# Expert weights spread to the partitions by single-pass fp32 products instead of bfloat16 ones

## The chip, the core and the metric

The kernel runs on one core of a Trainium2 chip. The metric is device time in microseconds: the median of several executions, 1898.24 us for the kernel before (three runs, 1897.74 to 1903.37). Its engines are PE (TensorE, with its weight loads listed apart as PEld), DVE (VectorE), ACT (ScalarE), POOL (GpSimd) and SP, which here only issues DMAs. Each works through its own queue in order; semaphores tie them together.

## What is computed

An attention layer and a mixture of experts, each added to its input and layer-normed, on 16 sequences of 512 tokens of width 128. Attention is gated and linear, with 8 heads; it isn't touched by the change apart from its last microseconds. What matters is the mixture in the feed-forward layer:

```python
h = x @ lin0_w + lin0_b
h = (silu(h @ w1 + b1)) * (h @ w2 + b2)
scores = softmax(h @ gate_w.T)                 # 8 routed experts
topv, topi = top_k(scores, 4); topv /= topv.sum()
combine = zeros(t, 8); combine[t, topi] = topv
yexp[e] = (silu(h @ exp_w1[e]) * (h @ exp_w3[e])) @ exp_w2[e]
routed = sum_e combine[:, e] * yexp[e]
shared = (silu(h @ sh_w1) * (h @ sh_w3)) @ sh_w2   # as wide as two experts
h = routed + shared
# then lin1 and a second swiglu
```

## The kernel before, in words

The program is written out by hand, engine by engine, and unrolled over the sequences. First the weights are read, folded and split in two fp32 halves each; then comes the attention stage for all 16 sequences (64 pairs of heads, one slot each), whose normed output stays on the chip; then the feed-forward stage for all 16.

In the feed-forward stage features lie on the partitions and the 512 tokens of a sequence in the free dimension. A product in full precision is three single-pass fp32 products (high by high, low by high, high by low; `three_passes`, L532 to L534). One sequence n runs through ten slots e = 0 to 9: the two halves of the shared expert (e = 0, 1), then the eight routed ones. In each slot PE issues `up` (two groups of three products, g and u), `down` of the expert three slots earlier (three products), for e of 2 and more one `spread_weights`, and at certain slots extras that belong to the sequences before and after: the transposes of the next input and of the routing weights (e = 0, 1), the next head (e = 2), the tail of the sequence before (products at e = 3, transposes at e = 4), and the gate products of the next sequence (e = 6, plain fp32).

`spread_weights` (L842 to L849) puts one expert's routing weight, which differs by token, on all 128 partitions, so that DVE can multiply the hidden values by it. The routing weights are held as three bfloat16 parts of eight experts, 24 rows by 512 tokens (`comb_t`); the stationary table `spread` has 24 rows by 128 columns per expert, with ones in the three rows of that expert. The product goes to the one bank `cb_ps`, which is free again when DVE has done the slot before (`v_gu`).

DVE multiplies per slot SiLU(g) by u (L1522, or L1527 for the shared halves) and the result by the spread weights (L1525). Then it does the extras: layer norm of the sequence before in slots 4 and 5 (L1288 to L1312, of which `mean` is L1301), logits of the next in slot 6, its ranking in slot 7 (L1480 to L1487) and its choice in slot 8 (L1493 to L1512). ACT takes SiLU of g (L1125), the high half of the gated values one slot behind (L1132), the exponential (L1119, with a table load before and after) and the head's and tail's SiLU. POOL takes the low half of the gated values (L500) and the power of the layer norm (L480).

Two of PE's waits matter. `up` may write its u bank only when DVE has done the expert two slots earlier (L838), which for e = 1 is the last of the sequence before; and a spread waits for DVE's product of the slot before.

`spread` is a buffer of its own. POOL fills it at the start of the kernel, in `pool_setup`, by a memset and three selects, between those of other constants; `CONST_POOL` counts these for PE and DVE.

Of the kernel before, what the change touches and what calls it, by code (L numbers as in the profile page):

```python
# [5 lines left out]
def gated_linear_attention_and_moe_block(  # L6
# [49 lines left out]
    f32r = mybir.dt.float32r  # L56
    bf16 = mybir.dt.bfloat16
    i32 = mybir.dt.int32
    ALU = mybir.AluOpType
    ACT = mybir.ActivationFunctionType  # L60
    AX = mybir.AxisListType

    B, T, D = x.shape
    H = Wq.shape[1] // D
    C = 128
    NC = T // C
    HP = 2
    NP = H // HP
# [17 lines left out]
    with ctx:  # L86
        def sb(name, shape, dt=fp32):
            return ctx.enter_context(nc.sbuf_tensor(name, shape, dt))

        def sem(name):  # L90
            return ctx.enter_context(nc.semaphore(name))
# [9 lines left out]
        ew_raw = sb("ew_raw", [128, 3, NE * FH])  # L101
        ew1_raw, ew3_raw, ew2_raw = (ew_raw[:, i, :] for i in range(3))
        PARTS = 3
        spread = sb("spread", [PARTS * E, E, 128], bf16)
        eye_bf = sb("eye_bf", [128, 128], bf16)
        gate_rows = sb("gate_rows", [E, D])
        gate_t = sb("gate_t", [128, C])
# [61 lines left out]
        comb = sb("comb", [128, NC, E])  # L169
        comb_rest = sb("comb_rest", [128, NC, E])  # L170
        comb_parts = sb("comb_parts", [128, NC, PARTS, E], bf16)
        comb_t = sb("comb_t", [PARTS * E, T], bf16)
        lg = sb("lg", [128, NC, E])
        lmax = sb("lmax", [128, NC])
        ex = sb("ex", [128, NC, E])
# [33 lines left out]
        ident_done = sem("ident_done")  # L209
        const_pool = sem("const_pool")  # L210
        const_dve = sem("const_dve")
        fold_pe = sem("fold_pe")
        fold_sb = sem("fold_sb")
        fold_bias = sem("fold_bias")
# [73 lines left out]
        def expert(e):  # L288

            return (e - NS) % NE  # L290
# [120 lines left out]
        def pool_setup(pool):  # L411
            nc.gpsimd.memset(ident[:, :], 0.0).then_inc(ident_done, 1)
            pool.wait_ge(ident_done, 1)
            nc.gpsimd.affine_select(out=ident[:, :], in_=ident[:, :], compare_op=ALU.not_equal, fill=1.0,
                                    base=0, pattern=[[-1, 128]], channel_multiplier=1).then_inc(ident_done, 1)
            nc.gpsimd.memset(ones[:, :], 1.0).then_inc(const_pool, 1)
            nc.gpsimd.memset(ones_wide[:, :], 1.0).then_inc(const_pool, 1)
            nc.gpsimd.memset(mask_half[:, :, :], 1.0).then_inc(const_pool, 1)
            nc.gpsimd.memset(earlier[:, :, :], 1.0).then_inc(const_pool, 1)
            nc.gpsimd.memset(expo[:, :], -0.5).then_inc(const_pool, 1)  # L420
            nc.gpsimd.memset(gate_t[:, :], 0.0).then_inc(const_pool, 1)
            nc.gpsimd.memset(spread[:, :, :], 0.0).then_inc(const_pool, 1)
            pool.wait_ge(const_pool, 7)

            nc.gpsimd.affine_select(out=earlier[:, :, :], in_=earlier[:, :, :], compare_op=ALU.is_ge, fill=0.0,
                                    base=-1, pattern=[[1, E], [-1, E]], channel_multiplier=0).then_inc(const_pool, 1)

            for i, m in enumerate((2, 4, 8, 16)):
                view = mask_half[:, i, :].rearrange("p (n m) -> p n m", m=m)
                nc.gpsimd.affine_select(out=view, in_=view, compare_op=ALU.is_ge, fill=0.0,  # L430
                                        base=0, pattern=[[-2 * m, 64 // m], [0, m]], channel_multiplier=1).then_inc(const_pool, 1)

            for i in range(PARTS):
                pool.wait_ge(const_pool, 12 + i)
                nc.gpsimd.affine_select(out=spread[:, :, :], in_=spread[:, :, :], compare_op=ALU.not_equal, fill=1.0,
                                        base=-i * E, pattern=[[-1, E], [0, 128]], channel_multiplier=1).then_inc(const_pool, 1)
            for i, m in enumerate((2, 4, 8, 16)):
                view = mask_half[:, i, :].rearrange("p (n m) -> p n m", m=m)
                nc.gpsimd.affine_select(out=view, in_=view, compare_op=ALU.is_ge, fill=0.0,
                                        base=m - 1, pattern=[[2 * m, 64 // m], [0, m]], channel_multiplier=-1).then_inc(const_pool, 1)  # L440

        CONST_POOL = 19

        @block.gpsimd
        def _(pool):
            pool_setup(pool)
            for i in range(2):
                nc.gpsimd.memset(at_sb[i][:, :, :], 0.0).then_inc(at_zero, 1)

            def norms(par, P):  # L450

                await_count(pool, ss_full, P * 2)
                def low_square(n):
                    pool.wait_ge(sq_full, P * 4 + n + 1)
                    pool.wait_ge(sq_top, P * 4 + n + 1)
                    nc.gpsimd.tensor_tensor(sq_lo[:, n, :], sq_sb[:, n % 2, :], sq_hi[:, n, :], ALU.subtract).then_inc(sq_done, 1)  # L456

                def inverse_norms(i):

                    pool.wait_ge(ss_evac, P * 2 + i + 1)  # L460
                    nc.gpsimd.tensor_tensor(rn_sb[par][:, i, :, :].rearrange("p h c -> p (h c)"), ss_sb[:, i * G:(i + 1) * G],  # L461
                                            expo[:, 0:G], ALU.pow).then_inc(rn_done, 1)

                for n in range(2 * HP - 1):
                    low_square(n)
                inverse_norms(0)
                low_square(2 * HP - 1)

                await_count(pool, q1_done, (P - 1) * 3)
                await_count(pool, k_up, (P - 1) * 6)  # L470
                await_count(pool, q_up, (P - 1) * 6)
                await_count(pool, s_done, (P - 1) * HP * (NC - 1))
                block_product(pool, nc.gpsimd, par, P, 0)
                inverse_norms(1)
                block_product(pool, nc.gpsimd, par, P, 1)

            def ln_rstd(n):

                pool.wait_ge(ve_done, n + 1)
                nc.gpsimd.tensor_tensor(rstd[:, :], ve[:, :], expo[:, 0:NC], ALU.pow).then_inc(rstd_done, 1)  # L480

            def body(b, first=False, last=False):
                for p, P, has_prev, has_next in slots(b, first, last):
                    if has_next:
                        norms((p + 1) % 2, P + 1)
                    if p == 1 and not first:
                        ln_rstd(b - 1)

            norms(0, 0)
            body(0, first=True)  # L490
            for b in range(1, B - 1):
                body(b)
            body(B - 1, last=True)
            ln_rstd(B - 1)

            def low_gc(n, par, e):

                k = n * NE + e
                pool.wait_ge(a_gc, k + 1)
                nc.gpsimd.tensor_tensor(gc_part[1][(par * NE + e) % 4], gc[(par * NE + e) % 4], gc_part[0][(par * NE + e) % 4].bitcast(fp32), ALU.subtract).then_inc(p_gc, 1)  # L500

            def ffn(b, first=False):
                for par in range(2):
                    for e in range(NE):
                        low_gc(b + par, par, e)
                        if e == 4 and not (first and par == 0):
                            ln_rstd(B + b + par - 1)

            ffn(0, first=True)
            for i in range(1, B // 2):  # L510
                ffn(2 * i)
            ln_rstd(2 * B - 1)
# [3 lines left out]
        def _(pe):  # L516
# [325 lines left out]
            def spread_weights(n, e):  # L842

                if e == NS:
                    pe.wait_ge(a_ct, n + 1)
                    await_count(pe, v_gu, n * NE)
                else:
                    pe.wait_ge(v_gu, n * NE + e)
                nc.tensor.matmul(cb_ps[:, :], spread[:, expert(e), :], comb_t[:, :], start=True, stop=True).then_inc(f_cb, 1)  # L849

            def down(n, par, e):

# [84 lines left out]
        def _(act):  # L937
# [172 lines left out]
            def head_xt(n, par):  # L1110

                act.wait_ge(v_xt32, n + 1)
                await_count(act, f_u, (n - 1) * NE)
                nc.scalar.activation(xt_sb[par][0][:, :], xt32, ACT.Copy).then_inc(a_xt, 1)

            def exp_logits(n):
                act.wait_ge(v_lg, n + 1)
                await_count(act, v_comb, n)
                nc.scalar.activation(ex[:, :, :], lg[:, :, :], ACT.Exp).then_inc(a_ex, 1)  # L1119
# [7 lines left out]
            def high_gc(n, par, e):  # L1127
# [3 lines left out]
                await_count(act, f_down, k - 3)  # L1131
                nc.scalar.activation(gc_part[0][(par * NE + e) % 4], gc[(par * NE + e) % 4], ACT.Copy).then_inc(a_gc, 1)  # L1132

            def take_weights_t(n):
                act.wait_ge(f_ct, n + 1)
                nc.scalar.activation(comb_t[:, :], h0_ps[0:PARTS * E, :], ACT.Copy).then_inc(a_ct, 1)
# [42 lines left out]
            head_x(0)  # L1179
            head_z(0)  # L1180
            head_xt(0, 0)
            exp_logits(0)
            ffn(0, first=True)
            for i in range(1, B // 2 - 1):
# [429 lines left out]
```

## Time and profile before

| what | value |
|---|---|
| median of three runs | 1898.24 us (1897.74 to 1903.37) |
| the profiled execution, its own time | 1900.64 us |
| its span in the profile | 1898.9 us |
| instructions | 70377 |
| PE busy | 1721.5 us, 91% of the span |
| DVE busy | 1586.7 us, 84% |
| ACT busy | 1196.6 us, 63% |
| POOL busy | 938.3 us, 49% |
| spread products (L849) | 128, 24x512 bfloat16 |

A row of a timeline gives the start, the duration, the engine, the line, the operation and its tiles as out<-in, and in brackets how long the engine sat idle before it and what ended that. Tiles carry the names of the buffers of the attention stage where these are used again: `wg` is the split input of the experts, `wq` and `wk` the gated values, `v_sb` the gated values before their split, `bank` any PSUM bank. PE's products are pipelined, so a product's listed duration is longer than the step to the next; the step between starts is the measure. Weight loads (PEld) run beside products.

### The profile page before, as it was taken

Reading aid. Unit: us, or ns where it says so; the run is one execution under the profiler, and the core shown is the slowest. Engines: PE = TensorE matmul, PEld = TensorE weight load, DVE = VectorE, ACT = ScalarE, POOL = GpSimd, SP = SyncE. Lnnn points to the kernel's source line nnn. Section 1 sums busy time; section 2 is a strip of 40 time slices with the busy share of each in tenths; the row PEclk is TensorE's granted clock in tenths of the full one; section 3 lists DMA queues with packets and bytes.
Section 4 is the critical chain, followed back from the end, with each engine's and each line's share of the span. In section 5 each row is a group of like instructions: output and inputs, shape, how many; then the busy total and the mean of one; then the engine's idle time right before and its main releaser. Section 6 shows DMA issues by size and latency. Waiting matters only on the chain.

```text
span 1898.9 us, 70377 instructions
## 1 busy us (share of the span) xinstructions
PE 1721.5 (91%) x29575; PEld 1374.2 (72%) x29575; DVE 1586.7 (84%) x3391; ACT 1196.6 (63%) x2608; POOL 938.3 (49%) x731
## 2 busy tenths in 40 slices
PE   6998999989899998989999898999789999999997
PEld 4777777777777777777777777777656666666664
DVE  5988989898898889888898988889767777877785
ACT  6776666667666666666667676666455555555553
POOL 6455545545554555455545544555234444444443
PEclk9999999999999999999999999999989999999999
DMA  7000000000000000000000000000000000000000
GB/s 206 8 3 9 3 8 3 8 4 8 8 3 9 3 8 3 9 8 3 8 3 9 3 9 9 3 8 3 2 12 18 17 23 12 23 12 23 12 17 12
DMA packets 28615, 26.25 MB, mean 14 GB/s; under 512 B 1928, under 2 KB 23696, under 8 KB 28304
## 3 DMA queue, kind: packets, MB, share of 16 engines
q1 hardware_dynamic: 28304, 21.77, 3.9%
q8 instruction: 236, 3.87, 0.9%
q14 instruction: 75, 0.61, 0.1%
HBM read 13.38 MB, written 4.19 MB: 9 GB/s over the span
## 4 chain that ended last, share of the span: by engine, by line
PE 55%; DVE 23%; issue 10%; ACT 9%; POOL 3%; DMA 0%; DVEq 0%; POOLq 0%; ACTq 0%; SPq 0%
PE bank L532 8%; PE bank L534 7%; PE bank L533 7%; PE bank L674 5%; DVE k_sb L1236 5%; PE bank L622 5%; PE bank L664 5%; PE bank L581 3%; PE bank L619 3%; POOL sq_lo L456 3%; PE bank L607 2%; PE bank L638 2%; DVE s_sb L1274 2%; PE bank L571 2%; DVE tot_sb L320 2%
## 5 line engine op out<-in xcount | busy, mean ns | idle before, releaser
L456 POOL TENSOR_TENSOR sq_lo<-sq_sb,sq_hi 128x512 bf16<-128x512 f32 x256 | 331.6, 1296 | 448.8 <-ACT sq_hi L962 448.6
L1236 DVE TENSOR_TENSOR k_sb<-k_sb,tot_sb 128x512 f32<-128x512 f32 (+1 forms) x384 | 383.5, 999 | 3.1 <-PE bank L622 3.0
L1236 DVE TENSOR_TENSOR qq_sb<-qq_sb,tot_sb 128x512 f32<-128x512 f32 (+1 forms) x384 | 261.1, 680 | 140.8 <-PE bank L619 133.6
L461 POOL TENSOR_TENSOR rn_sb<-ss_sb,expo 128x8 f32<-128x8 f32 x128 | 220.8, 1725 | 107.8 <-DVE ss_sb L1281 107.8
L1009 ACT ACTIVATE at_sb<-diag_sb 32x256 f32<-32x256 f32 x256 | 106.0, 414 | 202.8 <-DVE diag_sb L1248 198.1
L984 ACT ACTIVATE v_sb<-bank,rn_sb 128x128 f32<-128x128 f32 x512 | 139.0, 383 | 60.0 <-PE bank L534 55.6
L500 POOL TENSOR_TENSOR wq_lo<-v_sb,wq_hi 128x512 fp32r<-128x512 f32 x80 | 103.7, 1297 | 145.8 <-ACT wq_hi L1132 145.8
L500 POOL TENSOR_TENSOR wk_lo<-v_sb,wk_hi 128x512 fp32r<-128x512 f32 x80 | 103.8, 1298 | 132.1 <-ACT wk_hi L1132 132.1
L664 PE MATMUL bank<-v_sb,at_sb 128*128 128x128 f32 x1024 | 150.5, 291 | 17.5 <-DVE res L1288 17.5
L619 PEld LDWEIGHTS bank<-qq_sb,k_sb 128*32 128x32 f32 x12288 | 124.6, 110 | 52.3 <-issue 38.9
L1125 ACT ACTIVATE sq_sb<-bank 128x512 f32<-128x512 f32 x160 | 95.6, 597 | 101.1 <-PE bank L534 99.6
L619 PE MATMUL bank<-qq_sb,k_sb 128*32 128x16 f32 x12288 | 141.3, 185 | 15.5 <-issue 10.7
L320 DVE TENSOR_TENSOR tot_sb<-tot_sb 128x128 f32<-128x128 f32 (+4 forms) x320 | 146.7, 459 | 4.4
L674 PE MATMUL bank<-s_sb,qq_sb 128*128 128x128 f32 x768 | 113.4, 284 | 38.4 <-DVE s_sb L1274 38.4
L532 PE MATMUL bank<-wg_hi,ew_hi 128*128 128x512 f32 x320 | 140.4, 439 | 6.6 <-DVE v_sb L1525 6.6
L664 PEld LDWEIGHTS bank<-v_sb,at_sb 128*128 128x128 f32 x1024 | 126.6, 194 | 22.5 <-issue 18.5
L973 ACT ACTIVATE a_sb<-bank 128x512 f32<-128x512 f32 x128 | 76.4, 598 | 98.0 <-PE bank L534 91.8
L622 PE MATMUL bank<-qq_sb,k_sb 128*32 128x32 f32 (+1 forms) x3072 | 119.0, 208 | 14.3 <-issue 12.4
L320 POOL TENSOR_TENSOR tot_sb<-a_sb 128x512 f32<-128x512 f32 x64 | 92.7, 1448 | 75.6 <-DVE s_sb L1274 67.3
L622 PEld LDWEIGHTS bank<-qq_sb,k_sb 128*32 128x32 f32 (+1 forms) x3072 | 104.0, 122 | 35.8 <-issue 29.3
L674 PEld LDWEIGHTS bank<-s_sb,qq_sb 128*128 128x128 f32 x768 | 96.0, 192 | 43.6 <-DVE s_sb L1274 42.9
L533 PE MATMUL bank<-wg_lo,ew_hi 128*128 128x512 f32 x320 | 126.5, 395 | 0.0
(204 smaller groups left out, 4726.6 us busy)
## 6 DMA issues: line engine op xcount, KB each, us to landing
x_nat<-in_L_attn_x_dram SPq DMA_DIRECT2D x16, 256.0 KB, 3.8
x_nat<-x_all SPq DMA_DIRECT2D x16, 256.0 KB, 2.5
out_dram<-k_sb SPq DMA_DIRECT2D x16, 256.0 KB, 2.3
ew_raw<-in_L_ffn_exp_w_dram SPq DMA_DIRECT2D x3, 512.0 KB, 5.7
qq_sb<-in_L_attn_Wq_dram SPq DMA_DIRECT2D x1, 512.0 KB, 4.0
qq_sb<-in_L_attn_Wk_dram SPq DMA_DIRECT2D x1, 512.0 KB, 6.2
k_sb<-in_L_attn_Wg_dram SPq DMA_DIRECT2D x1, 512.0 KB, 7.0
k_sb<-in_L_attn_Wv_dram SPq DMA_DIRECT2D x1, 512.0 KB
```

Of the source, the lines that this page charges most:

```text
L320: ops.tensor_tensor(tot(par, 2 * m), src[:, :, 0], src[:, :, 1], ALU.mult).then_inc(tot_pool if n < 2 else tot_done, 1)
L456: nc.gpsimd.tensor_tensor(sq_lo[:, n, :], sq_sb[:, n % 2, :], sq_hi[:, n, :], ALU.subtract).then_inc(sq_done, 1)
L461: nc.gpsimd.tensor_tensor(rn_sb[par][:, i, :, :].rearrange("p h c -> p (h c)"), ss_sb[:, i * G:(i + 1) * G], expo[:, 0:G], ALU.pow).then_i ...
L500: nc.gpsimd.tensor_tensor(gc_part[1][(par * NE + e) % 4], gc[(par * NE + e) % 4], gc_part[0][(par * NE + e) % 4].bitcast(fp32), ALU.subtra ...
L532: nc.tensor.matmul(out_ap, stat(0), mov(0), start=start, stop=False)
L533: nc.tensor.matmul(out_ap, stat(0), mov(1), start=False, stop=False)
L619: mm = nc.tensor.matmul(out[n * SB:(n + 1) * SB, g * HB:(g + 1) * HB], k_sb[par][:, left:left + SB], halves(qd_sb[par][:, left:left + SB], ...
L622: mm = nc.tensor.matmul(out[2 * m * n:2 * m * n + m, g * m:(g + 1) * m], k_sb[par][:, left:left + m], qd_sb[par][:, left + m:left + 2 * m] ...
L664: nc.tensor.matmul(y_ps[:, c * D:(c + 1) * D], at_sb[par][:, h * NC + c, :], v_sb[par][:, c, h * D:(h + 1) * D], start=p == 0 and h == 0 a ...
L674: mm = nc.tensor.matmul(y_ps[:, c * D:(c + 1) * D], qd_sb[par][:, lo:lo + C], s_sb[:, h, c - 1, :], start=False, stop=p == NP - 1 and h == ...
L984: last = nc.scalar.activation(v_sb[par][:, c, h * D:(h + 1) * D], pj[n][:, at:at + D], ACT.Copy, scale=rn_sb[par][:, 1, h, c:c + 1])
L1236: return nc.vector.tensor_tensor(view, view, by, ALU.mult)
```

## The change

The table is no longer a bfloat16 buffer of its own. It lies, as fp32 for single-pass products (f32r), in the second halves of the two parts of `wvo`, a weight of the attention stage whose first halves the feed-forward stage already uses. It is made by a memset and three selects on POOL in `tot_sb[0]`, another buffer of the attention stage, when all slots but the last of the attention stage are done with that buffer, and copied from there by two ACT copies of 24x512 that also convert it; they stand in ACT's queue ahead of the first sequence's exponential. `comb_t` becomes f32r, written by the same ACT copy. The memset and selects at the kernel's start go. PE waits once more before the first spread of each sequence. Count and shape of the spread products don't change.

```diff
-        spread = sb("spread", [PARTS * E, E, 128], bf16)
...
-        comb_t = sb("comb_t", [PARTS * E, T], bf16)
+        comb_t = sb("comb_t", [PARTS * E, T], f32r)
+        spread_raw = tot_sb[0][0:PARTS * E, :].rearrange("p (e i) -> p e i", e=E)
+        spread = [wvo[e // 4][0:PARTS * E, T + e % 4 * 128:T + e % 4 * 128 + 128] for e in range(E)]
...
-            nc.gpsimd.memset(spread[:, :, :], 0.0).then_inc(const_pool, 1)
-            pool.wait_ge(const_pool, 7)
+            pool.wait_ge(const_pool, 6)
...
-            for i in range(PARTS):
-                pool.wait_ge(const_pool, 12 + i)
-                nc.gpsimd.affine_select(out=spread[:, :, :], in_=spread[:, :, :], compare_op=ALU.not_equal, fill=1.0,
-                                        base=-i * E, pattern=[[-1, E], [0, 128]], channel_multiplier=1).then_inc(const_pool, 1)
+            pool.wait_ge(const_pool, 11)
...
-        CONST_POOL = 19
+        CONST_POOL = 15
+
+        def spread_setup(pool):
+
+            pool.wait_ge(k_up, (B * NP - 1) * 6)
+            pool.wait_ge(q_up, (B * NP - 1) * 6)
+            pool.wait_ge(s_done, (B * NP - 1) * HP * (NC - 1))
+            nc.gpsimd.memset(spread_raw, 0.0).then_inc(spread_pool, 1)
+            for i in range(PARTS):
+                pool.wait_ge(spread_pool, 1 + i)
+                nc.gpsimd.affine_select(out=spread_raw, in_=spread_raw, compare_op=ALU.not_equal, fill=1.0,
+                                        base=-i * E, pattern=[[-1, E], [0, 128]], channel_multiplier=1).then_inc(spread_pool, 1)
...
             body(B - 1, last=True)
+            spread_setup(pool)
             ln_rstd(B - 1)
...
                 if e == NS:
+                    pe.wait_ge(spread_done, 2)
                     pe.wait_ge(a_ct, n + 1)
...
-                nc.tensor.matmul(cb_ps[:, :], spread[:, expert(e), :], comb_t[:, :], start=True, stop=True).then_inc(f_cb, 1)
+                nc.tensor.matmul(cb_ps[:, :], spread[expert(e)], comb_t[:, :], start=True, stop=True).then_inc(f_cb, 1)
...
+            def spread_to_f32r():
+
+                act.wait_ge(spread_pool, PARTS + 1)
+                for i in range(2):
+                    nc.scalar.activation(wvo[i][0:PARTS * E, T:2 * T], tot_sb[0][0:PARTS * E, i * T:(i + 1) * T],
+                                         ACT.Copy).then_inc(spread_done, 1)
...
             head_xt(0, 0)
+            spread_to_f32r()
             exp_logits(0)
```

## Rows read from the trace of the kernel before

**Rows 1.** Busy time by stage: window, its length, then busy time of each engine.

```profile
1395.00:1880.00 485.00, 468.49 (x2007) 324.75 (x2006) 376.83 (x822) 272.54 (x446) 217.98 (x172) 1.00 0.05 16
```

**Rows 2.** Who waited for whom, 1395 to 1880 us: total us, times, longest.

```profile
PE bank L532 <- DVE v_sb L1525: 6.6, 15, 0.9
PE bank L849 <- DVE v_sb L1525: 6.3, 15, 0.4
```

**Rows 3.** Timeline of PE around one spread product (slot 3).

```profile
1520.73 0.40 PE L534 MATMUL bank<-wq_hi,ew_lo 128*128 128x512 f32 x1
1521.06 0.38 PE L849 MATMUL bank<-comb_t,spread 24*128 24x512 bf16 x1
1521.38 0.51 PE L532 MATMUL bank<-wvo_hi,swf_hi 128*128 128x512 f32 x1
1521.72 0.40 PE L533 MATMUL bank<-wvo_lo,swf_hi 128*128 128x512 f32 x1
1521.95 0.40 PE L534 MATMUL bank<-wvo_hi,swf_lo 128*128 128x512 f32 x1
```

**Rows 4.** Groups of weight loads in the stage: busy us, mean ns | idle before.

```profile
L533 PEld LDWEIGHTS bank<-wg_lo,ew_hi 128*128 128x128 f32 x320 | 60.7, 190 | 7.6
L849 PEld LDWEIGHTS bank<-comb_t,spread 24*128 24x128 bf16 x128 | 11.6, 91 | 52.8 <-issue 34.6 <-DVE v_sb L1525 18.2
```

**Rows 5.** Timeline of PE at two other changes of type.

```profile
1858.41 0.40 PE L534 MATMUL bank<-wq_hi,ew_lo 128*128 128x512 f32 x1
1858.74 0.39 PE L826 MATMUL bank<-eye_bf,comb_parts 128*24 128x128 bf16 x4
...
1510.60 0.39 PE L534 MATMUL bank<-wq_hi,ew_lo 128*128 128x512 f32 x1
1510.83 0.60 PE L804 MATMUL bank<-ident,x_nat 128*128 128x128 f32 x4
```

**Rows 6.** Timeline of PE: its two stops in one sequence.

```profile
1512.53 0.50 PE L532 MATMUL bank<-wg_hi,ew_hi 128*128 128x512 f32 x1 [0.40 <-DVE v_sb L1525]
1531.03 0.39 PE L849 MATMUL bank<-comb_t,spread 24*128 24x512 bf16 x1 [0.42 <-DVE v_sb L1525]
```

**Rows 7.** Timeline of DVE and POOL in slot 4 of that sequence.

```profile
1525.42 0.69 DVE L1525 TENSOR_TENSOR v_sb<-kt_sb,bank 128x512 f32<-128x512 f32 x1 [0.25 <-PE bank L849]
1527.82 0.16 DVE L1299 TENSOR_TENSOR lt<-stats 128x4 f32<-128x4 f32 x1
1528.01 1.20 DVE L1301 TENSOR_SCALAR mean<-lt 128x4 f32<-128x4 f32 x1
1527.90 1.27 POOL L500 TENSOR_TENSOR wq_lo<-v_sb,wq_hi 128x512 fp32r<-128x512 f32 x1 [1.68 <-ACT wq_hi L1132]
```

**Rows 8.** Timeline of ACT, DVE and POOL in slots 7 and 8, one sequence earlier.

```profile
1501.90 0.60 ACT L1125 ACTIVATE sq_sb<-bank 128x512 f32<-128x512 f32 x1 [1.59 <-PE bank L534]
1508.87 1.32 DVE L1500 TENSOR_TENSOR comb<-picked,rden 128x32 f32<-128x32 f32 x1
1508.86 1.29 POOL L500 TENSOR_TENSOR wk_lo<-v_sb,wk_hi 128x512 fp32r<-128x512 f32 x1 [0.50 <-ACT wk_hi L1132]
```

**Rows 9.** POOL's instructions of lines 422 and 435: ns min/median/max.

```profile
L422 POOL MEMSET spread<- x1: 941/941/941, 2.2 to 2.2; 24x1024 bf16 x1
...
L435 POOL TENSOR_SCALAR_AFFINE_SELECT spread<-spread x3: 1081/1082/1882, 4.9 to 7.3; 24x1024 bf16<-24x1024 bf16 x3
```

**Rows 10.** The chain that ended last, 0 to 60 us: start, us, what.

```profile
1.84 6.22 DMA qq_sb<-in_L_attn_Wk_dram
...
9.17 1.30 DVE wk_lo L1328
10.47 1.19 DVE wg_lo L1328
```

**Rows 11.** Timeline of DVE in the last slot of the attention stage.

```profile
1359.59 0.69 DVE L1236 TENSOR_TENSOR qq_sb<-qq_sb,tot_sb 128x512 f32<-128x512 f32 x1 [0.41 <-issue]
1360.20 0.68 DVE L1236 TENSOR_TENSOR k_sb<-k_sb,tot_sb 128x512 f32<-128x512 f32 x1
```

**Rows 12.** Timeline of ACT: first exponential, and a copy of routing weights.

```profile
1386.64 0.23 ACT L1119 ACTIVATE ex<-lg 128x32 f32<-128x32 f32 x1 [0.66 <-DVE lg L1469]
...
1514.87 0.59 ACT L1136 ACTIVATE comb_t<-bank 24x512 bf16<-24x512 f32 x1 [0.24 <-PE bank L826]
```

More of the change, by code:

```diff
@@ L211, in gated_linear_attention_and_moe_block @@
         const_dve = sem("const_dve")
+        spread_pool = sem("spread_pool")
+        spread_done = sem("spread_done")
         fold_pe = sem("fold_pe")
```

## The prediction

> **What bounds the kernel now.** I read the busy time by stage first. The change's 128 spread products all lie in the feed-forward stage, which begins near 1395 us; there PE is busy 468.49 of 485 us, VectorE (DVE) 376.83 [rows 1]. That looks like a stage bound by PE alone, in which every nanosecond taken from PE comes off the end. The second view, who waited for whom in that stage, says otherwise: PE stops twice in each sequence for DVE, 15 times at the second hidden product group of the next sequence (L532, 6.6 us) and 15 times at a spread product (L849, 6.3 us) [rows 2]. So the stage is a relay. PE sets the pace in one stretch and DVE in the next, and only what PE saves in its own stretches counts.
>
> The third view is PE's timeline around one spread product [rows 3]. Between single-pass fp32 products of 512 columns the starts are 0.23 us apart (1521.72 to 1521.95). The bfloat16 spread starts 0.33 after the product before it (1520.73 to 1521.06), the next fp32 product 0.32 later, the one behind that 0.34 later: 0.99 us for three steps that take 0.69 between products of one type. That it is the type and not the 24 rows is argued from another pair: the bfloat16 transposes of the weights contract over all 128 rows and also start 0.33 after the fp32 product before them (1858.41 to 1858.74), while a switch from single-pass fp32 to plain fp32 starts 0.23 after (1510.60 to 1510.83) [rows 5].
>
> **The change, part by part.**
>
> *A spread slot on PE.* If a 24-row single-pass product loads its weights under its forerunner as the 128-row ones do, a slot falls from 0.99 to 0.69 us; with the starts rounded to 0.01 I take the lower 0.29. Where a plain fp32 product follows (slot e = 4 before the transposes of the tail, slot e = 6 before the gate) only the way in and 0.09 of the way out go: 0.18. The time between PE's starts hardly depends on the load's own length, which rises from 91 to 190 ns [rows 4], as long as it lies under a product.
>
> Of the two types bfloat16 has the shorter load, 91 against 190 ns [rows 4]. The Trainium skill (TensorE: Matmul & The Clock Gate, Weight-path perf modes) states that the fast weight load is given to 128 weights of a type other than FP32, and so speaks against this change: the new weights would lose it. Where such loads are bared at each slot the time would be the 1904.4 us of the slower rival below, against 1887.4 where they are covered; no row of this trace shows a 24-row fp32 load.
>
> *What of it reaches the end, per sequence.* I follow the relay from one stop to the next.
> (a) From DVE's release at 1512.53 [rows 6] through ACT and DVE's split of the next input to the transposes of the routing weights, nothing of PE's is late; no saving. From there PE sets the pace through the spreads of slots 2, 3 and 4. It saves 0.29 + 0.29 and the way into slot 4, 0.10: DVE's product with the spread weights of slot 4 (start 1525.42 [rows 7]) comes 0.68 earlier.
> (b) From there to the stop at 1531.03 [rows 6] DVE is never idle: product, residual, layer norm, the two products of slot 5. It does not shorten by itself. But inside it the mean (L1301) takes 1.20 us where its neighbours of the same 128x4 size take 0.16, and it ends at 1529.21, when POOL's subtraction ends (1527.90 + 1.27 = 1529.17) [rows 7]: it is held for the POOL instruction. POOL's start hangs on PE's first product group of slot 5, which gains the 0.68 and the 0.09 of slot 4's way out. So POOL ends 0.77 earlier, and the stop at 1531.03 would come 0.77 earlier. The catch: POOL now starts 0.08 after L1299 starts (1527.82); moved 0.09 nearer, the two tie. If L1299 is held too, it and the mean behind it end one after the other: about 0.26 us (0.20 from L1299's start to the mean's, and its own tail) lost, so 0.51. A row for such a tie is the routing weights' product at 1508.87, held to the end of a POOL instruction that began 0.01 before it [rows 8]. Between 0.51 and 0.77 I take the middle, 0.64.
> (c) From 1531.03 on, the gate products and the first product group of slot 7 release ACT's SiLU (its like one sequence earlier at 1501.90, after 1.59 idle for PE [rows 8]), then the exponential, then DVE's ranking without a pause up to the next release. PE's share of this is one spread slot whose load is bared anyway by the wait: 0 to 0.09, I take 0. PE's savings in slots 5, 7, 8 and 9 (and the rest of 6) only make its two stops longer.
> 15 sequences times 0.64 is 9.6 us (7.7 to 11.6, with (c) 12.9).
>
> *The edges of the stage.* Sequence 0 has no tail work on DVE and no stop at a spread (15 stops in 16 sequences): four slots at 0.29 and slot 6 at 0.18, 1.3 us. After the last stop of sequence 15 there is no ranking: slots 7 and 8 at 0.29, the way out of 6 and into 9 at 0.08 and 0.09: 0.75 us.
>
> *The start.* POOL loses a memset of 0.94 us and three selects of 1.08 to 1.88 [rows 9]. The chain of waits of the start runs through the DMA of Wk, ACT's rounding and DVE's subtractions [rows 10], not through POOL's constants. What POOL does next moves up beside the first subtraction, which has room before Wk lands; the selects that now run beside DVE's second subtraction (1.30 against 1.19 for the third) go. Between 0.4 gained and 0.4 lost I take 0.1 gained: it is nearest to those two rows.
>
> *The end of attention.* The same four instructions on POOL [rows 9], now on fp32, now start when the second-last slot's states are done, just ahead of DVE's growths at 1359.59 and 1360.20 [rows 11], both on the path. POOL has no other work there and the next norm is far off, so its own queue, with the layer norm's power behind, is not late. What it can cost is holding DVE. Growths and selects would alternate; the first growth probably starts beside the memset and the second before the first select. Cost between 0 and 4.2 us, the memset at 0.94 and three selects at their median 1.08; I take 0.5, near the lower end, because a late third or fourth growth has products of other slots before it on PE.
>
> *ACT.* Two copies of 24x512, at 0.59 as the like copy shows [rows 12], stand ahead of the exponential's table load. The exponential now idles 0.66 for DVE [rows 12]; 1.18 less 0.66 is 0.5 us later, and behind it wait DVE's ranking and PE: on the path. Bounds 0.4 and 1.2. The copy of the routing weights keeps its shape. PE's new wait stands behind two others at slot 2 that are met early; nothing queues for it.
>
> *Sum.* 9.6 + 1.3 + 0.75 + 0.1 - 0.5 - 0.5 = 10.8 us less. The span goes from 1898.9 to 1888.1, the profiled execution from 1900.64 to 1889.8; that one lies 2.4 us above the median, and taken off the median 1898.24 it gives 1887.4 us.
>
> **Rivals.**
> *Slower: the load stays bared.* If a 24-row load cannot be laid under a 128-row product, the drain stays on both sides and the load is 0.19 instead of 0.09 [rows 4]: 0.10 more per slot. It decides wherever the step from the product before to the second one after exceeds 0.99. Three slots per sequence count: 15 x 0.30 = 4.5, edges 0.8, one-off costs 0.9: 1904.4 us. For it: no 24-row fp32 product is in the trace. Against it: the 128-row bfloat16 pair shows the same loss, so rows don't make it.
> *Half of the stall stays.* The way in is smooth, but the way out from 24 rows to 128 drains: 0.10 per slot; 15 x 0.30 + 0.5 + 0.2 less 0.9: 4.3 us gained, 1893.9.
> *The hold goes.* If DVE's mean starts before POOL's subtraction (now 0.11 behind [rows 7]), another 1.0 us per sequence goes: 1872. My shift goes the other way, so it needs a later POOL.
> *PE alone sets the end.* All 128 slots at 0.29 are 37 us: about 1862. The two stops of rows 2 speak against it; they would have to vanish.
>
> **How the numbers follow.** Forecast 0.66, half 0.14, slower 0.08, hold goes 0.08, PE alone 0.04. The range holds the first two cases: low, all bounds at their best, 12.9 + 2.05 + 0.4 - 0.4 = 15 us, 1883; high, half the stall with the POOL work at its upper bound, 1893.9 + 3.7, some 1897. It leaves out 0.20. A difference of 0.3%, 5.7 us, is about what can be told from no change: faster 0.78 (forecast and the two larger gains), same 0.14, slower 0.08.
>
> **What would show it.** The spread products as 24x512 fp32, starting 0.23 after the product before and 0.23 before the next, their loads under the product before. The two waits of rows 2 longer, not gone: some 0.4 us more per stop at the spread (1.05 saved by PE before it, less the 0.64), up to 0.9 at L532. Start of slot 4's spread 0.68 nearer to the release before it. The mean still long; L1299 short or long tells the tie. The start-to-start of the spreads is what would make the whole wrong: at 0.33 there is no gain; and stops that shrink instead of growing would mean a larger one.

## The result, and the profile after

The change makes the kernel 0.4 to 0.6% slower; a faster one was forecast.

| | before | changed kernel |
|---|---|---|
| median | 1898.83 us (4 runs) | 1911.87 us (4 runs, 1909.05 to 1913.41) |
| ratio | | 1.0060, 95% interval 1.0045 to 1.0074 |
| profiled execution, span | 1900.64, 1898.9 us | 1909.05, 1907.3 us |
| forecast | | 1887.4 us, range 1883 to 1897 |

A later comparison of the same two kernels (e6 below) gave 1901.28 (15 runs) and 1909.97 us (10 runs), ratio 1.0038 (1.0024 to 1.0051); the ratios, here and below, are estimates from whole sets of runs and differ a little from the quotients of the medians. The two profiled executions have the same mean granted clock, 0.990, and lie 8.4 us apart; I follow these two.

Who waited for whom on PE from 1400 to 1880 us, in the feed-forward stage of the changed kernel (us in total, times, longest):

```profile
PE bank L861 <- DVE v_sb L1545: 3.8, 14, 0.3
...
PE bank L543 <- DVE v_sb L1545: 0.5, 1, 0.5
```

These are the two stops of [rows 2], which were 6.3 and 6.6 us, 15 times each. (The last spread stop of the slower kernel lies behind 1880 us; with it there are 15 here too, 4.1 us.) They should have grown. They shrank: PE reached them later, so it was slowed, not sped up. The next view, PE's timeline at the spread product of slot 3 (start, us), answers to [rows 3]:

```profile
1523.92 0.39 PE L545 MATMUL bank<-wq_hi,ew_lo 128*128 128x512 f32 x1
1524.24 0.50 PE L861 MATMUL bank<-comb_t,wvo_hi 24*128 24x512 f32 x1
1524.66 0.50 PE L543 MATMUL bank<-wvo_hi,swf_hi 128*128 128x512 f32 x1
1525.00 0.39 PE L544 MATMUL bank<-wvo_lo,swf_hi 128*128 128x512 f32 x1
```

The three steps are 0.32, 0.42 and 0.34: 1.08 us, where 0.69 was forecast and the bfloat16 product took 0.99. The loads of the same moment:

```profile
1523.70 0.19 PEld L545 LDWEIGHTS bank<-wq_hi,ew_lo 128*128 128x128 f32 x1
1524.24 0.18 PEld L861 LDWEIGHTS bank<-comb_t,wvo_hi 24*128 24x128 f32 x1 [0.35 <-issue]
1524.66 0.19 PEld L543 LDWEIGHTS bank<-wvo_hi,swf_hi 128*128 128x128 f32 x1 [0.25 <-issue]
```

A 128-row load starts with the product before its own (L545's at 1523.70, its product at 1523.92). The 24-row load starts only at 1524.24, with its own product, and so does the 128-row load behind it, at 1524.66. Below, such a load is called bare, and one that starts with the product before its own is called covered. As an fp32 load it is also longer, 181 ns for each of the 128 against 91 ns [rows 4].

PE's stop at the spread of slot 6, and that of the next sequence, with the place of the other stop between them:

```profile
1502.69 0.49 PE L861 MATMUL bank<-comb_t,wvo_lo 24*128 24x512 f32 x1 [0.27 <-DVE v_sb L1545]
...
1515.65 0.50 PE L543 MATMUL bank<-wg_hi,ew_hi 128*128 128x512 f32 x1
...
1534.43 0.49 PE L861 MATMUL bank<-comb_t,wvo_lo 24*128 24x512 f32 x1 [0.27 <-DVE v_sb L1545]
```

From stop to stop, the period of one sequence, it is 31.74 us; before it was 31.33 (1499.70, one sequence ahead of the stop in [rows 6], to 1531.03). The 0.41 us split into 0.28 between L543 and the spread (18.50 to 18.78: the slower spreads of slots 2 to 4, about 0.1 each) and 0.13 behind the spread (12.83 to 12.96: slot 6's own load).

The 8.4 us of the profiled pair, place by place: 0.40 up to the last state update of the attention stage, -0.03 of it at the start and the rest ahead of anything that the change touches there (1358.46 against 1358.06; in e1, with the code of the changed kernel up to there, it was 1357.86, and in e3, with that of the kernel before, 1359.17, so this is scatter); end of attention 0.43; ACT 0.40; 15 sequences at 0.41, 6.2; and 1.0 in the first and last sequence, the rest of the 7.2 us by which the stretch from the first transposes of the routing weights to the end grew (506.8 to 514.0).

The two one-off costs in the timeline of the changed kernel, on POOL and DVE and then on ACT:

```profile
1360.82 4.21 POOL L451 TENSOR_SCALAR_AFFINE_SELECT tot_sb<-tot_sb 24x1024 f32<-24x1024 f32 x3
1361.40 2.09 DVE L323 TENSOR_TENSOR tot_sb<-tot_sb 128x32 f32<-128x32 f32 x3
1364.01 1.57 DVE L1256 TENSOR_TENSOR k_sb<-k_sb,tot_sb 128x512 f32<-128x512 f32 x1
```

```profile
1385.42 0.61 ACT L1150 ACTIVATE wvo_hi<-tot_sb 24x512 fp32r<-24x512 f32 x1
1385.94 0.61 ACT L1150 ACTIVATE wvo_lo<-tot_sb 24x512 fp32r<-24x512 f32 x1
...
1387.87 0.23 ACT L1131 ACTIVATE ex<-lg 128x32 f32<-128x32 f32 x1
```

While POOL's selects run, DVE's three small products take 2.09 instead of 0.60 us and a growth 1.57 instead of 0.69; some of that is taken up by a wait that DVE had anyway, and 0.43 is left. The exponential starts 1.23 us later than in [rows 12]: 0.40 up to the state update, 0.43, and 0.40 of the two copies.

### The profile page after: what moved, and what is told of

Read it like the earlier page. It is cut to its first block, busy times and chain, and to the rows that moved or that the text cites. A ratio compares the mean times of both kernels' runs of the same rounds, so it can differ in the third digit from the quotient of the medians.

```text
span 1907.3 us, 70381 instructions
## 1 busy us (share of the span) xinstructions
PE 1735.2 (91%) x29575; PEld 1385.1 (73%) x29575; DVE 1586.7 (83%) x3391; ACT 1200.2 (63%) x2610; POOL 939.1 (49%) x731
## 4 chain that ended last, share of the span: by engine, by line
PE 54%; DVE 23%; issue 9%; ACT 9%; POOL 3%; DMA 0%; DVEq 0%; ACTq 0%; POOLq 0%; SPq 0%
PE bank L543 8%; PE bank L545 7%; PE bank L544 6%; PE bank L685 5%; DVE k_sb L1256 5%; PE bank L633 5%; PE bank L675 5%; PE bank L592 3%; PE bank L630 3%; POOL sq_lo L466 3%; PE bank L618 2%; DVE s_sb L1294 2%; PE bank L649 2%; PE bank L582 2%; DVE tot_sb L323 2%
## 5 line engine op out<-in xcount | busy, mean ns | idle before, releaser
L323 DVE TENSOR_TENSOR tot_sb<-tot_sb 128x128 f32<-128x128 f32 (+4 forms) x320 | 151.0, 472 | 4.4
L543 PE MATMUL bank<-wg_hi,ew_hi 128*128 128x512 f32 x320 | 140.8, 440 | 1.5 <-DVE v_sb L1545 0.5
L545 PE MATMUL bank<-wg_hi,ew_lo 128*128 128x512 f32 x320 | 126.2, 394 | 0.0
```

What stands on the lines that cost most here:

```text
L323: ops.tensor_tensor(tot(par, 2 * m), src[:, :, 0], src[:, :, 1], ALU.mult).then_inc(tot_pool if n < 2 else tot_done, 1)
L543: nc.tensor.matmul(out_ap, stat(0), mov(0), start=start, stop=False)
L545: return nc.tensor.matmul(out_ap, stat(1), mov(0), start=False, stop=stop)
```

## The experiments

The theory after the result: a load is laid under the running product only where its operand has the same 128 rows; the type of the operand is not what bares it. I set out with this; e2, e5 and e8 changed it. The rivals: the type matters, the one-off setup is the cost, or the relay worked out in the prediction was wrong as well.

Run to run, a kernel's time follows its mean granted clock: in a line fitted to the 74 runs of the experiments and of the kernel before beside them (each kernel with its own level), 0.001 of clock goes with 1.05 us. Where I say "at one clock" I mean the mean brought to 0.990 by that line; it gives 1900.8 us before and 1910.6 for the changed kernel. That the clock is the cause was not tested. In the feed-forward stage (1395 to 1880 us) the granted clock is 1.00 in every trace, so the periods and steps below need no such line.

**e1: the changed kernel with 128 rows.** The table and comb_t fill all 128 partitions with zeros behind the 24 rows; ACT clears comb_t once with one more copy.

```diff
-        comb_t = sb("comb_t", [PARTS * E, T], f32r)
-        spread_raw = tot_sb[0][0:PARTS * E, :].rearrange("p (e i) -> p e i", e=E)
-        spread = [wvo[e // 4][0:PARTS * E, T + e % 4 * 128:T + e % 4 * 128 + 128] for e in range(E)]
+        ROWS = 128
+        comb_t = sb("comb_t", [ROWS, T], f32r)
+        spread_raw = tot_sb[0][0:ROWS, :].rearrange("p (e i) -> p e i", e=E)
+        spread = [wvo[e // 4][0:ROWS, T + e % 4 * 128:T + e % 4 * 128 + 128] for e in range(E)]
...
+            nc.scalar.activation(comb_t[:, :], tot_sb[0][0:ROWS, 0:T], ACT.Copy).then_inc(spread_done, 1)
```

> The changed kernel with the table and the transposed routing weights on all 128 rows, the added rows zero; one more ACT copy clears them. Theory rows: the bared load comes with a change between 24-row and 128-row operands; then the spread starts 0.23 us after the product before it and the next one 0.23 after, three steps take 0.69 instead of 1.09, and the relay of the blind forecast holds: about 1888 us (1885 to 1891). Rival wait: the load is bared because the spread product waits for a semaphore of DVE; then the steps stay 0.32 and 0.43 and the time stays near 1912.

Measured: 1889.36 us (5 runs) against 1900.23 before (15 runs on the same chip), ratio 0.9946 (0.9927 to 0.9966). PE at a spread product, and its load:

```profile
1500.56 0.39 PE L546 MATMUL bank<-wk_hi,ew_lo 128*128 128x512 f32 x1
1500.79 0.39 PE L862 MATMUL bank<-comb_t,wvo_lo 128*128 128x512 f32 x1
1501.02 0.39 PE L544 MATMUL bank<-wg_hi,ew_hi 128*128 128x512 f32 x1
```

```profile
1500.57 0.19 PEld L862 LDWEIGHTS bank<-comb_t,wvo_lo 128*128 128x128 f32 x1
```

Steps of 0.23 and 0.23, the load under the product before: this is the slot that the prediction had forecast, reached by the rows and not by the type alone. The rival, a load bared by the wait for DVE's semaphore, falls: that wait is still there. So the rest of the forecast can be read here. The stops of PE, and DVE and POOL in slot 4:

```profile
1497.48 0.51 PE L862 MATMUL bank<-comb_t,wvo_lo 128*128 128x512 f32 x1 [0.92 <-DVE v_sb L1548]
...
1510.25 0.51 PE L544 MATMUL bank<-wg_hi,ew_hi 128*128 128x512 f32 x1 [0.66 <-DVE v_sb L1548]
...
1528.11 0.51 PE L862 MATMUL bank<-comb_t,wvo_lo 128*128 128x512 f32 x1 [0.92 <-DVE v_sb L1548]
```

```profile
1524.77 1.30 POOL L512 TENSOR_TENSOR wq_lo<-v_sb,wq_hi 128x512 fp32r<-128x512 f32 x1 [1.44 <-ACT wq_hi L1145]
1524.82 1.27 DVE L1322 TENSOR_TENSOR lt<-stats 128x4 f32<-128x4 f32 x1
1526.12 0.17 DVE L1324 TENSOR_SCALAR mean<-lt 128x4 f32<-128x4 f32 x1
```

The period is 30.63 us, 0.70 below 31.33: 0.64 of it between L544's stop and the spread's (18.50 to 17.86), 0.06 behind (12.83 to 12.77).

**e2: the kernel before with 128 rows.** Only the bfloat16 table and comb_t change; POOL fills comb_t with zeros at the start.

```diff
-        spread = sb("spread", [PARTS * E, E, 128], bf16)
+        ROWS = 128
+        spread = sb("spread", [ROWS, E, 128], bf16)
...
-        comb_t = sb("comb_t", [PARTS * E, T], bf16)
+        comb_t = sb("comb_t", [ROWS, T], bf16)
...
+            nc.gpsimd.memset(comb_t[:, :], 0.0).then_inc(const_pool, 1)
```

> The kernel before, bfloat16 as it was, with table and routing weights on 128 rows, the added rows zero from the start. Theory rows alone: steps of 0.23, three in 0.69 to 0.70, nothing at the end of attention, about 1887 us. Rival rows and type: a change of type between bfloat16 and fp32 bares the load too; then the steps stay 0.33 and 0.32, three in 0.99, and the time stays at 1898 to 1900.

Measured: 1888.82 us (5 runs), ratio 0.9938 (0.9918 to 0.9959); once more on the other chip, as e7, 1889.46 (6 runs), ratio 0.9937 (0.9914 to 0.9960).

```profile
1503.50 0.40 PE L536 MATMUL bank<-wk_hi,ew_lo 128*128 128x512 f32 x1
1503.74 0.39 PE L851 MATMUL bank<-comb_t,spread 128*128 128x512 bf16 x1
1503.78 0.58 PE L534 MATMUL bank<-wg_hi,ew_hi 128*128 128x512 f32 x1
1504.20 0.39 PE L535 MATMUL bank<-wg_lo,ew_hi 128*128 128x512 f32 x1
```

```profile
1503.74 0.10 PEld L851 LDWEIGHTS bank<-comb_t,spread 128*128 128x128 bf16 x1 [0.27 <-issue]
```

From L536 to L535 it is 0.70 us, as with fp32 on 128 rows (only the sum is to be compared: the starts in between lie unevenly, 0.24, 0.04 and 0.42); the switch of type costs nothing. The load is still listed as bare, at 1503.74 with its own product, as the 24-row one was. So a bare load is not by itself a loss, and my theory above is wrong in that: what went with the zeros is the loss in the steps. The whole gain that the change was forecast to bring is to be had in bfloat16, without a new table. The rival that the type matters for the time falls.

> The kernel of e2 once more, beside e5 and the changed kernel on one chip. Theory (the stall belongs to the row count): about 11 us below the kernel before, ratio 0.993 to 0.995; period from stop to stop 30.5 to 30.7 us against 31.33 before.

e7's period is 30.57 us (1500.67 to 1531.24), as expected.

**e3: the setup alone.** The kernel before, with its bfloat16 products, and with POOL's four instructions, ACT's two copies and PE's wait of the change; the copied table is not used.

```diff
             body(B - 1, last=True)
+            spread_setup(pool)
             ln_rstd(B - 1)
...
             head_xt(0, 0)
+            spread_to_f32r()
             exp_logits(0)
...
+                    pe.wait_ge(spread_done, 2)
                     pe.wait_ge(a_ct, n + 1)
```

> The kernel before with only what the change adds besides the products: memset and three selects on POOL at the end of attention, two ACT copies ahead of the first exponential, PE's extra wait; the products stay bfloat16 from the old table, nothing reads the new one. From the two traces the end of attention costs 0.43 us and the copies 0.40: 0.8 us, 1899.6. Rival: the added work costs most of the 13 us of the change; then 1905 or more.

Measured: 1902.71 us (10 runs), ratio 1.0012 (1.0000 to 1.0024): 2.5 us in the medians, 2.3 at one clock. Its period is that of before (1501.69 to 1533.03, 31.34), and DVE shows the same 2.09 and 1.57 us, ACT the same two copies at 0.61, which the trace puts at 0.83 together. So the setup is a small part of the loss, and the rest of the loss belongs to the products. Between 0.83 and 2.3 us its price stays open; in e3's profiled execution, 2.0 us longer than that of the kernel before, 1.11 of the 2.0 lie ahead of the setup (1359.17 against 1358.06).

**e4: 64 rows.** e1 with ROWS = 64, one run.

> As the 128-row fp32 kernel, with 64 rows. Theory any shortfall of rows: steps as with 24 rows, 0.32 and 0.43, time near 1910. Rival a count below a quarter of the rows is what matters: steps of 0.23, near 1888.

```profile
1500.29 0.39 PE L546 MATMUL bank<-wq_hi,ew_lo 128*128 128x512 f32 x1
1500.61 0.50 PE L862 MATMUL bank<-comb_t,wvo_hi 64*128 64x512 f32 x1
1501.04 0.50 PE L544 MATMUL bank<-wg_hi,ew_hi 128*128 128x512 f32 x1
```

0.32 and 0.43, as with 24 rows; 1910.53 us in the one run. Half the rows are as bad as a fifth: no gradual gain.

**e5: 128 columns too.** e2, and the stationary operand of the transposes of the routing weights padded from 24 to 128 columns. This takes the prediction's own pair of rows [rows 5] apart, which differed in type and in columns.

```diff
-        comb_parts = sb("comb_parts", [128, NC, PARTS, E], bf16)
+        comb_pad = sb("comb_pad", [128, NC, 128], bf16)
+        comb_parts = comb_pad[:, :, 0:PARTS * E].rearrange("p c (i e) -> p c i e", i=PARTS)
...
-                    mm = nc.tensor.matmul(h0_ps[0:PARTS * E, c * C:(c + 1) * C],
-                                          comb_parts[:, c, :, :].rearrange("p i e -> p (i e)"), eye_bf[:, :], start=True, stop=True)
+                    mm = nc.tensor.matmul(h0_ps[:, c * C:(c + 1) * C],
+                                          comb_pad[:, c, :], eye_bf[:, :], start=True, stop=True)
```

> Like e2 (bfloat16 table and comb_t on 128 rows, zeros behind the 24), and also the bfloat16 transposes of the routing weights get a 128-column stationary operand (zeros behind the 24 columns), so that their output has 128 rows. This takes the column count, which the prediction's own pair of rows could not tell from the type, apart from the rest. Theory (only the number of rows decides; these transposes have 128 rows before and after): no change against e2, the first transpose still starts 0.33 us after the fp32 product before it or whenever its DVE operand or its wait allows, 1888 to 1890 us. Rival (a short column count bares the load too): the steps into and out of the transposes fall from 0.33 and 0.34 to about 0.23, up to 0.2 us per sequence on the path, 15 x 0.2 = 3 us: about 1886 us.

PE at these transposes in the same late sequence, first e2, then e5:

```profile
1848.39 0.40 PE L536 MATMUL bank<-wq_hi,ew_lo 128*128 128x512 f32 x1
1848.71 0.39 PE L828 MATMUL bank<-eye_bf,comb_parts 128*24 128x128 bf16 x4
1849.04 0.50 PE L534 MATMUL bank<-wg_hi,ew_hi 128*128 128x512 f32 x1
```

```profile
1849.26 0.40 PE L537 MATMUL bank<-wq_hi,ew_lo 128*128 128x512 f32 x1
1849.50 0.40 PE L829 MATMUL bank<-eye_bf,comb_pad 128*128 128x128 bf16 x4
1849.71 0.48 PE L535 MATMUL bank<-wg_hi,ew_hi 128*128 128x512 f32 x1
```

The loads of the transposes, first e2, then e5:

```profile
1848.71 0.21 PEld L828 LDWEIGHTS bank<-eye_bf,comb_parts 128*24 128x24 bf16 x4 [0.36 <-issue]
1849.50 0.23 PEld L829 LDWEIGHTS bank<-eye_bf,comb_pad 128*128 128x128 bf16 x4 [0.28 <-issue]
```

With 24 columns the way in is 0.32, with 128 it is 0.24, and the way out falls from 0.33 to 0.21; the type is the same. My theory (rows alone decide) falls here and its rival holds in the steps: too few columns cost time as too few rows do. In both kernels the load is listed with its own product, so here too the steps differ and not the place of the load. The period is 30.43 us (1501.35 to 1531.78), 0.14 below e7's, 15 times 0.14 is 2.1 us. The medians, 1889.70 (6 runs) and 1889.46, don't tell the two apart; at one clock they are 1886.0 and 1888.3, with standard errors of 0.5 and 0.9. e5 has the shortest period of all kernels run, and beats both the kernel before (0.9938, 0.9916 to 0.9959) and the changed one.

**e6: the changed kernel again, on the chip of e5, e7 and e8.**

> The changed kernel as it is, on the same chip as the others. Theory (0.41 us per sequence for the bared fp32 load, 15 times 6.2 us, and some 0.8 us for the setup at the end of attention and ACT's copies, plus the two edges of the stage): 8 to 11 us above the kernel before, and e3, which has the setup alone, accounts for 1 to 3 of them. Rival (the setup costs more than e3 showed when the products are fp32): the period is under 31.5 us and the excess lies ahead of the first spread product.

Measured: 1909.97 us, 8.7 above before, 9.8 at one clock; period 31.74 (1503.46 to 1535.20), the same as in its first trace. The rival, a period under 31.5, falls.

**e8: each spread product twice.** The changed kernel with the 24-row product issued twice in a row; one run.

```diff
+                nc.tensor.matmul(cb_ps[:, :], spread[expert(e)], comb_t[:, :], start=True, stop=True)
                 nc.tensor.matmul(cb_ps[:, :], spread[expert(e)], comb_t[:, :], start=True, stop=True).then_inc(f_cb, 1)
```

> The changed kernel with each 24-row spread product issued twice in a row into the same bank (the second with start, so the value stands). Theory (the load is bared where the row count of the load differs from that of the running product): 0.32 into the first, 0.23 between the two, 0.42 out of the second; about 0.23 us per slot more on PE, three slots per sequence on the path, near 1920 us. Rival (a short operand is never loaded under a running product, whatever runs): 0.32 in, 0.33 to 0.42 between the two, 0.42 out; near 1926 to 1930 us.

PE, then the loads of the two:

```profile
1524.22 0.40 PE L545 MATMUL bank<-wq_hi,ew_lo 128*128 128x512 f32 x1
1524.55 0.50 PE L861 MATMUL bank<-comb_t,wvo_hi 24*128 24x512 f32 x1
1524.89 0.39 PE L862 MATMUL bank<-comb_t,wvo_hi 24*128 24x512 f32 x1
1525.21 0.51 PE L543 MATMUL bank<-wvo_hi,swf_hi 128*128 128x512 f32 x1
1525.55 0.40 PE L544 MATMUL bank<-wvo_lo,swf_hi 128*128 128x512 f32 x1
```

```profile
1524.55 0.18 PEld L861 LDWEIGHTS bank<-comb_t,wvo_hi 24*128 24x128 f32 x1 [0.37 <-issue]
1524.65 0.18 PEld L862 LDWEIGHTS bank<-comb_t,wvo_hi 24*128 24x128 f32 x1
```

The second 24-row load is covered: it starts at 1524.65, under the first product, with no idle time shown. Neither theory had the single steps right: 0.34 between the two and 0.32 out, where 0.23 and 0.42 were expected. The sum of the four steps, 1.33 us, is that of the theory (1.31) and not that of the rival (1.41 at least). The time does not decide: it is one run at a granted clock of 0.993, and at one clock its 1920.64 becomes 1923.8, between the theory's 1920 and the rival's 1926. The period is 32.66 us (1502.54 to 1535.20), 0.92 more than in e6, where three slots at 0.23 would make 0.69; no wait of PE for DVE is left between 1400 and 1880 us, so PE alone sets the pace there and further slots count. That 1920 was met is luck. Read with the other timelines: a change of operand size costs 0.10 in the step before the load, and an fp32 product with a bare load then takes 0.50 and a step of 0.34 instead of 0.39 and 0.23. Two changes of size at 0.10 and two such products at 0.11 are 0.42; measured is 0.41 here and 0.39 with a single short product. The bfloat16 product of before keeps its 0.39 with a bare load [rows 3], so only the fp32 product behind it pays 0.11: 0.31, where 0.30 is measured (0.99 less 0.69). This split fits the steps; no run tested it by itself.

## Why the prediction was wrong, point by point

- *The failing step* is the sentence "That it is the type and not the 24 rows is argued from another pair". The pair was the bfloat16 transposes, which have 128 rows [rows 5]; but they have 24 columns. Two things differed from the running product, type and size, and I named the type. e2 changes the rows and keeps the type: the loss goes. e5 changes the columns and keeps the type: the loss goes there too. The same sentence stood against the rival that came true and brought its chance down to 0.08. In its place the runs show that a slot of 24 rows costs 1.08 us in fp32 and 0.97 to 0.99 in bfloat16, and 0.68 to 0.70 in either type once it has 128 rows. The step from single-pass to plain fp32 in [rows 5], 0.23, fits size too: both operands there are 128x128. And the trace of the kernel before held a pair that differs in size and not in type, two plain fp32 groups behind the same kind of product in the attention stage (their moving operands differ too, 16 and 128 columns):

```profile
605.85 0.40 PE L534 MATMUL bank<-xT_hi,wg_lo 128*128 128x512 f32 x1
606.18 0.74 PE L619 MATMUL bank<-qq_sb,k_sb 128*32 128x16 f32 x64
...
618.54 0.40 PE L534 MATMUL bank<-xT_hi,wk_lo 128*128 128x512 f32 x1
618.78 0.83 PE L650 MATMUL bank<-v_sb,kt_sb 128*128 128x128 f32 x6
```

With 32 columns the step is 0.33, with 128 it is 0.24.
- *The bare load.* The prediction called the lost 0.10, 0.09 and 0.11 a load that isn't laid under the running product. e2's load isn't either, and nothing is lost; so the place of the load is a sign that goes with the loss in fp32, and not shown as its cause.
- *The slot.* Forecast 0.29 less, measured 0.09 more (1.08 against 0.99). The 0.29 was right for a covered load: with 128 rows it is 0.23 a step (e1).
- *The rival "the load stays bared"* named what came, a loss at 24 rows of either type, with 1904.4 us. Its 0.10 a slot was right (0.09), and so were its three slots a sequence (0.28 against 0.30). It left out slot 6's bared load, 0.13 a sequence, by taking part (c) as 0: "whose load is bared anyway by the wait" forgot that the bared load had become longer: the product with it is listed with 0.49 us, the bfloat16 one with 0.39 [rows 6]. 15 times 0.13 is 2.0 us. Put on its own base of 1900.64 with that term, it comes to 1908.8, against 1909.05; the 1909.05 holds 0.4 of scatter in the attention stage, so the closeness is in part luck.
- *Parts (a), (b) and (c), the relay,* were right in their path, given a slot of 0.69; e1 shows it. I said 0.64 us from one stop to the other, between a tie at 0.51 and a clean 0.77, and 0 to 0.09 behind; e1 has 0.64 and 0.06. The 0.64 itself was luck: it was the middle of two cases, and one came, the tie, which I had put at 0.51. POOL's subtraction started at 1524.77, 0.05 ahead of the instruction in front of the mean, which was then held (1.27 us) in place of the mean (1.20 in [rows 7], 0.17 in e1). Counted from the stop at L544, POOL ended 0.82 earlier than before (I said 0.77), and the tie took back 0.18 of that (I said 0.26). The stop at the spread grew by 0.50 (0.42 to 0.92; I said 0.4), the other by 0.26 (up to 0.9); part of what PE saved went into a third stop, 0.40 at the spread of slot 9 (1505.88), which I did not have. The sum of 10.8 us stands beside 10.9 in e1's medians (1900.23 less 1889.36), but two errors cancel in it: in the profiled executions the stretch from the first transposes of the routing weights to the end fell by 13.3 us (506.8 to 493.5), where I had 11.65, and all ahead of it cost 1.6, where I had 0.9; e1's work ahead of it is larger than the change's.
- *The start.* Taken as 0.1 gained between 0.4 either way; 0.03 gained.
- *The end of attention.* 0.5 taken, 0.43 measured. DVE was held by the selects, as feared; not the growths beside the memset but the small products and the fourth growth behind them.
- *ACT.* 0.5 taken with a lower bound of 0.4; 0.40 measured.
- *The Trainium skill's rule on fast weight loads* (TensorE: Matmul & The Clock Gate, Weight-path perf modes), which spoke against the change, had the sign right. The trace agrees with the lengths: 181 ns for the fp32 load of 24 rows, 91 for the bfloat16 one [rows 4]. The difference of 90 ns matches the 0.09 by which a slot grew; that it is the cause is argued, not shown. With 128 rows the same difference is worth nothing that the runs could tell: 188 ns in e1 and 96 in e2, slots of 0.68 to 0.70 in both, and 1889.36 and 1888.82 us.
- *What would show it.* The first sign, "at 0.33 there is no gain", was well chosen: the step in was 0.32. The second I had read wrongly, shrinking stops as a larger gain. The stops shrank to a loss: they say that PE arrives later or DVE earlier, and here it was PE.

## What to carry to other kernels

A small product between full 128x128 ones costs more than its own step: 0.3 us a slot with a 24-row bfloat16 operand here, 0.4 with fp32; filling the operand with zeros to 128 rows (and, at the transposes, to 128 columns) took that away, in either type, and made the kernel 0.6% faster. Before arguing from a pair of rows, list everything in which the two differ: the pair that I had changed type and columns at once. And shrinking waits of the bounding engine are no gain until one knows whether it arrives later or the other earlier.

## What the runs showed of the hardware

Beside full products of 512 columns, a group of another operand size cost time: the step into it was 0.32 to 0.33 us instead of 0.23 to 0.24 with 24 or 64 rows (before, after, e4), 24 columns (e2) or 32 columns (attention stage before), and the ways out were longer too. With 128x128 operands on both sides nothing was lost, whatever the type (e1, e2, e5). Of two 24-row products in a row the second had its load laid under the first, and the pair lost about as much as one alone, 0.41 against 0.39 us (e8). In single-pass fp32 the place of the load went with this: covered between operands of one size (e1, e8), bare where the size changed (after, e4). In bfloat16 it did not: the load was bare with 24 rows (before) and with 128 (e2), with loss and without. Why a change of size costs time was not shown.

The Trainium skill (TensorE: Matmul & The Clock Gate, The mechanism) lists from traces that loads overlap running products only where their row groups differ, though it also lets a load into the background weight buffer go ahead. The measurement differs from the first: in e1 a load of all 128 rows ran under a product of all 128 rows.

The length of a load hardly depended on its rows: 181 ns for 24, 188 for 128. The hold of a small DVE instruction by a running POOL one moved with the start of POOL from one instruction to its neighbour, and kept its length (1.20 on the mean before, 1.27 on the one ahead of it in e1): in e1 POOL started 0.85 us earlier after PE's stop (14.52 against 15.37), and that was worth 0.64.
